# A seventh weight slot, weights rounded in quarters after every block, and x1 as the first sums

### What is the reference?

```python
x = x + jnp.tanh(g_xattn[0]) * xattn(layernorm(x), ctx_1024, ...)
xf = layernorm(x).reshape(-1, 512)                 # 2048 tokens
idx, w = route(xf, Wr, br)                         # 6 of 32 experts each
gate = jnp.zeros((T, E)).at[jnp.arange(T)[:, None], idx].add(w)

def step(acc, ew):
    w1, w2, g = ew                                 # [256, 512], [512, 256], [T]
    h = jnp.square(jax.nn.relu(xf @ w1.T)) @ w2.T
    return (acc + g[:, None] * h, None)
acc, _ = jax.lax.scan(step, jnp.zeros_like(xf), (W1, W2, gate.T))
shared = jnp.square(jax.nn.relu(xf @ Ws1.T)) @ Ws2.T
out = x + jnp.tanh(g_ffn[0]) * (shared + acc)
```

### Which lines change?

There are seven weight slots. Weight chunks are split one after each block, beginning with the last block of the window before, and a chunk that reuses a slot waits for an older window's results. The first two experts' sets are split in the routing stage, behind its own work on ScalarE and VectorE. Routing issues three gathers, and the expert stage begins with the other five. The array x1 lives only in the mixing stage: its rows are stored as the initial values of the first array of sums in place of zeros, after the shared expert has been added, and the finish stage adds the two arrays alone.

```diff
-W_SLOTS = 6
+W_SLOTS = 7
+FIRST = 3
...
 # mixing, GpSimd
-                            for rows in sums_scr:
-                                pool.dma_start(rows[bass.ds(t * P, P), :], zeros[:]).then_inc(s["rows_cleared"], 16)
+                            pool.dma_start(sums_scr[1][bass.ds(t * P, P), :], zeros[:]).then_inc(s["rows_cleared"], 16)
...
+                        if before and c == 3:
+                            for j in range(TILES):
+                                at = TILES * (b - 1) + j
+                                pool.wait_ge(s["s_added"], at + 1)
+                                pool.dma_start(sums_scr[0][bass.ds(at * P, P), :], x1[:, bass.ds(at, 1), :].rearrange("p o d -> p (o d)")) \
+                                    .then_inc(s["rows_cleared"], 16)
...
+def split_high(act, u, c, w_raw, w_in, w_hi, w_high, y_done):
+    if c == 0:
+        act.wait_ge(w_in[u % W_RAW], 16 * (u // W_RAW + 1))
+        if u >= W_SLOTS:
+            act.wait_ge(y_done, WINDOW * (u - 3))
+    act.copy(w_hi[chunk_of(u, c)], w_raw[u % W_RAW][:, chunk_of(0, c)[2]]).then_inc(w_high, 1)
+
+def split_low(dve, u, c, w_raw, w_hi, w_lo, w_high, w_low):
+    dve.wait_ge(w_high, W_CHUNK * u + c + 1)
+    dve.tensor_tensor(w_lo[chunk_of(u, c)], w_raw[u % W_RAW][:, chunk_of(0, c)[2]], f32(w_hi[chunk_of(u, c)]), ALU.subtract).then_inc(w_low, 1)
...
 # routing, GpSimd
-                for i in range(len(xg)):
+                for i in range(FIRST):
                     pool.indirect_dma_start(out=xg[i][:], ...)
 # routing, ScalarE (new) and VectorE (behind all else)
+                for u in range(W_RAW):
+                    for c in range(W_CHUNK):
+                        split_high(act, u, c, w_raw, w_in, w_hi, w_high, None)
...
+                for u in range(W_RAW):
+                    for c in range(W_CHUNK):
+                        split_low(dve, u, c, w_raw, w_hi, w_lo, w_high, w_low)
 # experts, GpSimd, ahead of its blocks
+                for n in range(FIRST, GATHERS):
+                    pool.indirect_dma_start(out=xg[n][:], ...)
 # experts, ScalarE (VectorE alike)
-        SPLITS = {1: (0,), 2: (1, 2), 3: (3,)}
-                            act.wait_ge(y_done, WINDOW * (u - 2))
-                for u in range(2):
-                    for c in range(W_CHUNK):
-                        split_high(u, c)
                 for i in range(2):
                     high_x(i, i)
+                split_high(act, 2, 0, w_raw, w_in, w_hi, w_high, y_done)
                 for s in range(BLOCKS + 2):
                     body(s, s % DEEP, s // DEEP)
-                    if s // WINDOW + 2 < EXPERTS:
-                        for c in SPLITS.get(s % WINDOW, ()):
-                            split_high(s // WINDOW + 2, c)
+                    u, c = (s + 1) // WINDOW + 2, (s + 1) % WINDOW
+                    if u < EXPERTS:
+                        split_high(act, u, c, w_raw, w_in, w_hi, w_high, y_done)
 # finish, VectorE
-                    dve.tensor_tensor(both[i][:], sums[0][i][:], sums[1][i][:], ALU.add).then_inc(both_done, 1)
-                    dve.wait_ge(both_done, t + 1)
-                    dve.tensor_tensor(total[:, bass.ds(t, 1), :].rearrange("p o d -> p (o d)"), both[i][:],
-                                      x1[:, bass.ds(t, 1), :].rearrange("p o d -> p (o d)"), ALU.add) \
+                    dve.tensor_tensor(total[:, bass.ds(t, 1), :].rearrange("p o d -> p (o d)"), sums[0][i][:], sums[1][i][:], ALU.add) \
                         .then_inc(total_done, 1)
```

More of the change, by code:

```diff
@@ L794, in _, with mix @@
                 iterations(pe, body)
-def mix(nc, sem, a_scr, x, wout, bout, g_xattn, g_ffn, ws1, ws2, wr, br, x1, xn_scr, sums_scr, chosen, ident):
+def mix(nc, sem, a_scr, x, wout, bout, g_xattn, g_ffn, ws1, ws2, wr, br, xn_scr, sums_scr, chosen, ident):
     with ExitStack() as es:
@@ L811, in mix @@
         MS = SHARED // P
+        x1 = sb("m_rows", [P, NT, DIM])
         zeros, one = sb("m_zeros", [P, DIM]), sb("m_one", [P, 1])
@@ L1234, in load_turned, with chunk_of, route @@
     sp.dma_start(w_raw[u % W_RAW][:], wt_scr[bass.ds(e, 1)].rearrange("o p n -> (o p) n")).then_inc(w_in[u % W_RAW], 16)
-def route(nc, sem, chosen, xn_scr, wt_scr, w_raw, w_in, xg, x_in, row_token, row_sum, block_plan, block_expert, expert_at, ident):
+def chunk_of(u, c):
+    return slice(None), u % W_SLOTS, slice(c * W_COLS // W_CHUNK, (c + 1) * W_COLS // W_CHUNK)
+def split_high(act, u, c, w_raw, w_in, w_hi, w_high, y_done):
[7 more added lines that the diff above has]
+    dve.tensor_tensor(w_lo[chunk_of(u, c)], w_raw[u % W_RAW][:, chunk_of(0, c)[2]], f32(w_hi[chunk_of(u, c)]), ALU.subtract).then_inc(w_low, 1)
+def route(nc, sem, chosen, xn_scr, wt_scr, w_raw, w_in, w_hi, w_lo, w_high, w_low, xg, x_in, row_token, row_sum, block_plan, block_expert, expert_at, ident):
     with ExitStack() as es:
@@ L1331, in _ @@
                     product.then_inc(tabled, 1)
+            @block.scalar
+            def _(act):
+                for u in range(W_RAW):
+                    for c in range(W_CHUNK):
+                        split_high(act, u, c, w_raw, w_in, w_hi, w_high, None)
             @block.vector
@@ L1445, in _, with experts @@
                 then(dve.tensor_copy(row_sum[:], sum_f[:]))
-def experts(nc, sem, wt_scr, w_raw, w_in, xn_scr, xg, x_in, sums_scr, row_token, row_sum, block_plan, block_expert, expert_at, ident):
+                for u in range(W_RAW):
+                    for c in range(W_CHUNK):
+                        split_low(dve, u, c, w_raw, w_hi, w_lo, w_high, w_low)
+def experts(nc, sem, wt_scr, w_raw, w_in, w_hi, w_lo, w_high, w_low, xn_scr, xg, x_in, sums_scr, row_token, row_sum, block_plan, block_expert, expert_at, ident):
     with ExitStack() as es:
@@ L1460, in ps @@
             return es.enter_context(nc.psum_tensor(f"e_{name}", [P, 512], F32))
-        w_hi, w_lo = (sb(f"w_{n}", [P, W_SLOTS, W_COLS], F32R) for n in ("hi", "lo"))
         DEEP = 4
-        CHUNK = W_COLS // W_CHUNK
         xT_hi, xT_lo = two("xT_hi", [P, DIM], F32R), two("xT_lo", [P, DIM], F32R)
@@ L1470, in experts @@
         added = [sem(f"e_added{i}") for i in range(2)]
-        w_high, w_low, x_turned, x_high, x_low, h_done, relu_done, square_done, h_turned, h_high, h_low, y_done, y_kept = (
-            sem(f"e_{n}") for n in ("w_high w_low x_turned x_high x_low h_done relu_done square_done "
+        x_turned, x_high, x_low, h_done, relu_done, square_done, h_turned, h_high, h_low, y_done, y_kept = (
+            sem(f"e_{n}") for n in ("x_turned x_high x_low h_done relu_done square_done "
                                     "h_turned h_high h_low y_done y_kept").split())
-        SPLITS = {1: (0,), 2: (1, 2), 3: (3,)}
-        def chunk_of(u, c):
-            return slice(None), u % W_SLOTS, slice(c * CHUNK, (c + 1) * CHUNK)
         def steps(engine, body):
@@ L1502, in _ @@
             def _(pool):
+                for n in range(FIRST, GATHERS):
+                    pool.indirect_dma_start(out=xg[n][:], out_offset=None, in_=xn_scr,
+                                            in_offset=bass.IndirectOffsetOnAxis(ap=row_token[:, n:n + 1], axis=0),
+                                            compute_op=ALU.bypass).then_inc(x_in[n], 16)
                 for b in range(BLOCKS):
@@ L1537, in body @@
                         high_x(s + 2, i)
[L1539 to L1542, removed]
-                            act.wait_ge(y_done, WINDOW * (u - 2))
-                    act.copy(w_hi[chunk_of(u, c)], w_raw[u % W_RAW][:, c * CHUNK:(c + 1) * CHUNK]).then_inc(w_high, 1)
-                for u in range(2):
-                    for c in range(W_CHUNK):
-                        split_high(u, c)
                 for i in range(2):
                     high_x(i, i)
+                split_high(act, 2, 0, w_raw, w_in, w_hi, w_high, y_done)
                 for s in range(BLOCKS + 2):
                     body(s, s % DEEP, s // DEEP)
-                    if s // WINDOW + 2 < EXPERTS:
-                        for c in SPLITS.get(s % WINDOW, ()):
-                            split_high(s // WINDOW + 2, c)
+                    u, c = (s + 1) // WINDOW + 2, (s + 1) % WINDOW
+                    if u < EXPERTS:
+                        split_high(act, u, c, w_raw, w_in, w_hi, w_high, y_done)
             @block.vector
@@ L1575, in body @@
                                           ALU.mult).then_inc(y_kept, 1)
[L1577 to L1584, removed]
                 for i in range(2):
                     low_x(i, i)
+                split_low(dve, 2, 0, w_raw, w_hi, w_lo, w_high, w_low)
                 for s in range(BLOCKS + 2):
                     body(s, s % DEEP, s // DEEP)
-                    if s // WINDOW + 2 < EXPERTS:
-                        for c in SPLITS.get(s % WINDOW, ()):
-                            split_low(s // WINDOW + 2, c)
+                    u, c = (s + 1) // WINDOW + 2, (s + 1) % WINDOW
+                    if u < EXPERTS:
```

(20 more changed lines are left out.)

### What did one profiled run look like?

How to read it: one execution, slowest core, us unless ns; L and a number is a source line. 1 busy time by engine, 2 the same in 40 slices (tenths; PEclk the granted TensorE clock), 3 DMA queues, 4 the chain that set the end, 5 groups by cost and what they waited for, 6 DMA issues and landing times. The chain is left out here.

```text
span 1586.2 us, 26894 instructions
## 1 busy us (share of the span) xinstructions
PE 1315.7 (83%) x7520; PEld 941.2 (59%) x7521; DVE 970.1 (61%) x1886; ACT 715.6 (45%) x1280; POOL 537.3 (34%) x460
## 2 busy tenths in 40 slices
PE   5997999999999999589995448888878888888770
PEld 4785444444444444367773437777777777777760
DVE  5874677777777775366557954555555555555535
ACT  3332377777777778322220014444444444444420
POOL 2332121222222211221111014556555556655640
PEclk9998599999999999799998778999999899989995
DMA  5778778988999984453310135778778777777768
GB/s 191 204 202 223 190 189 230 212 213 226 218 211 222 217 222 126 148 177 122 113 68 20 54 100 140 168 165 176 173 170 185 177 171 170 170 162 172 149 97 318
DMA packets 177163, 272.09 MB, mean 172 GB/s; under 512 B 38048, under 2 KB 105632, under 8 KB 168896
## 3 DMA queue, kind: packets, MB, share of 16 engines
q1 hardware_dynamic: 142112, 184.70, 42.1%
q0 software_dynamic: 32672, 82.33, 26.0%
q10 hardware_dynamic: 2304, 4.20, 0.7%
HBM read 160.79 MB, written 109.84 MB: 171 GB/s over the span
## 5 line engine op out<-in xcount | busy, mean ns | idle before, releaser
L672 DVE TENSOR_REDUCE a_tops<-a_top_ps 128x1 f32<-128x512 f32 x512 | 329.5, 685 | 130.0 <-PE a_top_ps L733 130.0
L1507 POOL DMA_INDIRECT sums_scr<-e_y,row_sum x128 | 218.7, 1709 | 227.9 <-DVE e_y L1574 218.9
L626 ACT ACTIVATE a_probs<-a_logit_ps 128x1024 f32<-128x1024 f32 x256 | 257.5, 1023 | 72.1 <-PE a_logit_ps L743 70.8
L1605 PE MATMUL e_h_ps<-e_w_hi,e_xT_lo 128*128 x512 | 157.1, 307 | 96.8 <-DVE e_w_lo L1579 85.9
L733 PE MATMUL a_top_ps<-k_op,q_op 48*128 48x512 f32 x512 | 188.1, 524 | 3.1 <-DVE a_tops L672 3.1
L1528 ACT ACTIVATE e_relu<-e_h_ps 128x256 f32<-128x256 f32 x128 | 49.2, 384 | 301.7 <-PE e_h_ps L1607 301.7
L1605 PEld LDWEIGHTS e_h_ps<-e_w_hi,e_xT_lo 128*128 128x128 f32 x512 | 105.5, 206 | 114.3 <-issue 110.0
L1567 DVE TENSOR_TENSOR e_hT_lo<-e_turn_h,e_hT_hi 128x256 fp32r<-128x256 f32 x128 | 54.1, 422 | 187.8 <-ACT e_hT_hi L1535 187.8
L596 POOL TENSOR_TENSOR a_less_hi<-a_minus,a_one 4x512 fp32r<-4x512 f32 x32 | 33.0, 1030 | 360.8 <-ACT a_minus L632 360.8
L1607 PE MATMUL e_h_ps<-e_w_lo,e_xT_hi 128*128 x512 | 153.7, 300 | 0.0
L1606 PE MATMUL e_h_ps<-e_w_hi,e_xT_hi 128*128 x512 | 153.1, 299 | 0.0
(11 more groups left out here) (303 smaller groups left out, 2585.1 us busy)
## 6 DMA issues: line engine op xcount, KB each, us to landing
wt_scr<-a_w_turned SPq DMA_DIRECT2D x32, 1024.0 KB, 4.2
w_raw<-wt_scr SPq DMA_DIRECT2D x32, 1024.0 KB, 8.2
w_raw<-in_L_ffn_W SPq DMA_DIRECT2D x32, 512.0 KB, 4.7
a_w_raw<-in_L_ffn_W SPq DMA_DIRECT2D x32, 512.0 KB, 4.6
q_op<-qT_scr SPq DMA_DIRECT2D x192, 64.0 KB, 4.4
k_op<-kT_scr SPq DMA_DIRECT2D x192, 64.0 KB, 4.6
sums_scr<-m_zeros POOLq DMA_DIRECT2D x34, 256.0 KB, 2.6
p_x<-in_x SPq DMA_DIRECT2D x4, 1024.0 KB, 11.9
```

The costliest lines, as they stand in the source:

```text
L626: act.activation(probs[s % 2][:, 2 * slot:2 * slot + 2, :].rearrange("p j q -> p (j q)"), logit_ps[slot][:], ACT.Exp, scale=1.0 / math.sqr ...
L672: dve.reduce_max(tops[i][:, head, c:c + 1], top_ps[odd][:], AX.X).then_inc(top_found, 1)
L1507: pool.indirect_dma_start(out=sums_scr[b % 2], out_offset=bass.IndirectOffsetOnAxis(ap=row_sum[:, b:b + 1], axis=0), in_=y[b % DEEP][:], i ...
L1605: pe.matmul(out, lo, w_high_part, start=first, stop=False)
```

### How fast was the old version?

| | us |
|---|---|
| median of 3 runs (1583.65 to 1588.66) | 1588.36 |
| the profiled execution: its own time | 1587.89 |
| its span | 1586.2 |
| PE busy | 1315.7 (83%) |
| DVE busy | 970.1 (61%) |
| ACT busy | 715.6 (45%) |
| POOL busy | 537.3 (34%) |
| one 256 KB store of zeros into the sums, issue to landing | 2.6 |

### What was expected?

The prediction took DMA transfers, about 0.93 busy, to bound the expert stage once TensorE's wait was gone. Its terms, 96 + 6 - 3 = 99 us less, gave 1489 us, with 1450 to 1530 as the range.

### Faster or slower?

Run time went down by 3.5%.

The kernel after the change takes 1531.76 us (median of 4 runs, 1523.55 to 1536.52) against 1586.01 us for the kernel before in the same comparison: a ratio of 0.9654, with a 95% interval of 0.9606 to 0.9703. So it is faster by 3.5%, or 54 us. The forecast was 99 us less, at 1489 us, and the measured time lies 2 us outside its range.

What follows compares the result with a forecast made beforehand.

Steps and rivals of the forecast that it cites:

- The wait at the start of a window: Expert stage: TensorE's wait for the last low part goes, with most of the slow clock, 134 to 144 us in all.
- The new bound of the expert stage: Expert stage: DMA transfers, about 0.93 busy, hold it at some 495 us in place of 591, 96 us less.
- The strongest way to a slower kernel: Expert stage: scatters crowded by weight loads land late, 4.6 us a block, 1592 us in all; chance of slower 0.03.
- The start of the expert stage: Ahead of the first expert product: five gathers gone and roundings hidden in routing, 6 us less.
- The stores of x1: Before routing: the four last x1 tiles are stored only after the last addition, about 3 us more.
- The final stage: End of the kernel: gains about nothing, being bound by transfers.

### Why was the prediction right in direction and wrong in size?

**The main cause of the outcome.** The kernel became 54 us faster because weights are rounded one quarter after every block and a block sooner (which of the two counts is open), so that TensorE no longer waits for the last low part at each window's start. With the old order of the roundings put back alone, and all else of the change kept, the kernel took 1585.5 us, as against 1586.5 us for the kernel before and 1531.8 us for the changed one, and TensorE's wait for low parts was back at 82.9 us (85.9 before, none after).

**The wait at the start of a window: right for the wait, half right for the clock.** The prediction read 18.67 us for a window of four blocks and 3.47 us for an undisturbed block, and said that the wait and most of the slow clock with it would go. The wait went. The granted clock of the stage rose from 0.92 to 0.96, about half of what it lacked. The 3.47 us of one block was also a little short: where nothing held the blocks, they took 3.6 us each, 461 to 463 us for the stage and not 445.

**The new bound of the expert stage: right in kind, wrong in mechanism and size, and the main error.** The prediction took the DMA engines' 461 us of busy time (some 10 us of them lie ahead of the stage), supposed that they would be 0.93 busy on the mean, and came to 495 us for the stage, 96 us less. The stage fell from 587.8 to 534.3 us, 53.5 less, with the DMA engines 0.82 busy. The step that failed is the overlap, for which the prediction had a mean: the weight load and the scatters do not share the DMA engines evenly, as a weight set of 1 MB comes in one burst per window. In a stretch of 4 us within it the DMA engines were full (307 GB/s) and TensorE worked 1.25 us; in the next they were 0.46 busy. GpSimd, which must see the scatter of two blocks before landed before it sends another, waited 90.4 us in 25 waits, about once a window. The burst's price is the stage's time less what it takes with nearly no weight bytes, 534.3 less 462.7, or 71.6 us.

The kernel before had the same burst, but it cost next to nothing there (GpSimd waited for a scatter once, 6.2 us). All 28 of its loads looked at were issued at the start of the gap of 6.8 to 9.6 us that TensorE's wait left between two scatters. The change closed that gap, and the load now falls between scatters that follow each other every 3.2 to 3.7 us. The wait that was taken away had thus hidden the burst. With the old order of the roundings put back alone, the loads fell into gaps of 6.5 to 9.7 us again, and GpSimd waited 19.6 us for scatters in 5 waits in place of 90.4 in 25.

The runs show that it is the burst and not the amount. With the weight loads cut to 1/32 of their bytes the stage took 462.7 us (the kernel 1457.0). With all bytes, but each load cut in four and spread over the window, it took 465.8 us (the kernel 1466.2), with the DMA engines 0.95 busy: so the 0.93 was attainable, only not by this change. What counts is that the load is spread, and not that its pieces are smaller: four pieces of 2 KB per partition issued at once left the kernel at 1524.8 us, with 27 gaps of more than 5 us between scatters as in the changed kernel itself, and four of 8 KB per partition spread over blocks gave 1459.5 us and no such gap. The Trainium skill, page "DMA: Bandwidth & Descriptors", section "Issuing engines are not separate DMA queues", says that transfers of SyncE and of GpSimd run on the same 16 DMA engines and interleave. This case agrees: in the changed kernel GpSimd's gathers took 7.2 us in the median beside SyncE's whole loads, and 4.4 us with nearly no weight bytes.

**The strongest way to a slower kernel: right in mechanism, too strong in size.** It had each block waiting for the scatter two before, at 4.6 us a block and 1592 us in all. The wait is real, but it holds one block in four: three follow at 3.2 to 3.7 us, and one comes after some 7.4 us. Its 1592 us also do not follow from its own terms: with the stage at its 591 us, 6 us less at the start and 3 more for x1, the sum is 1585.

**The start of the expert stage: right in sign, 4 us too small.** Expected were 6 us less, from five gathers moved and the first roundings hidden in routing. From the list of tokens to the first expert product it was 20.26 us before and 10.51 after, 9.75 less. ScalarE does wait for the third expert's weights, for 3.01 us, but behind its work for the first product, which therefore isn't held.

**The stores of x1: right in sign, 5 us too small.** Expected were 3 us more, from the landing of one store of 256 KB. From the start of the last addition to VectorE's first work in routing it was 1.12 us before and 8.25 after, 7.1 more, as GpSimd also issues two more stores of zeros behind the last x1 store and waits for all to land. The transfers end some 4.5 us after the start of the last addition, so 3.7 us of the stretch come behind them, and these runs do not show what fills them. The routing stage itself took 1.0 us more. With zeros stored early and no x1 store (x1 is then left out of the result) the kernel took 1520.9 us in place of 1531.8, and the stretch was 1 us again. These two errors nearly cancel by luck (4 less, 5 more), so that the miss of some 44 us is that of the expert stage, 42.5.

**The final stage: right.** It was to gain about nothing, being bound by transfers. From the last product to the end it is 49.7 us before and 50.1 after, with one addition per tile in place of two.

### What carries over to other kernels?

When a wait in front of the busiest engine is to be taken away, look at what happens during it: here each large load that was looked at had fallen into the idle stretch that the wait made, and the load's burst became a wait of its own once the stretch was gone. Look at the DMA share in stretches shorter than one large load, and not only at its mean over the stage. Where a small transfer that others wait for shares the DMA engines with a large load, try the large one in pieces, issued over its whole allowance of time; here that was worth 65 to 72 us of 1532, more than the change itself. Stores put behind the last computation of a stage, with a barrier after them, cost 7.1 us here, more than twice the 2.3 to 2.7 us from issue to landing of one of them; price such a tail by a measured one.

### What did the runs show that was not expected?

- The DMA engines can be kept 0.95 to 0.97 busy for 460 us at 212 to 214 GB/s, with scatters, gathers and loads mixed, if the loads are spread; this row over the stage is of the kernel whose weight loads came in four pieces of 32 partitions each, one per block:

```profile
946.00:1410.00 464.00, 456.14 (x3070) 413.66 (x3069) 310.21 (x503) 263.30 (x632) 332.97 (x252) 0.99 0.97 214
```

- The granted clock of TensorE over the stage, as a share of full speed, rose as its waits went: 0.92 with the wait at each window (TensorE busy 495 of 588 us), 0.96 with the waits for transfers (482 of 534), and 0.99 with nearly none (461 of 469, with the loads in quarters). Its busy time for the same matmuls fell from 495 to 461 us, so part of the gain of a removed wait comes through the clock.
- At the start of routing TensorE had been idle for 9.39 us in the kernel after, and for 2.26 us before. The granted clock was 0.50 (the lower level, 1.2 GHz) from 873 to 875 us after, and 1.00 (2.4 GHz) from 866 to 868 us before. The first two matmuls of routing took 2.08 us together in place of 1.12, which is the 1 us that routing became longer. First the row before, then the row after:

```profile
866.18 1.12 PE L1314 MATMUL r_count<-chosen,r_ones 128*128 128x512 f32 x2 [2.26 <-POOL r_before_mask L1302]
```

```profile
873.00 2.08 PE L1342 MATMUL r_count<-chosen,r_ones 128*128 128x512 f32 x2 [9.39 <-POOL r_before_mask L1330]
```
